# Early expert tiles take turned up products from weights that SyncE copies

### What does this kernel compute?

```python
def reference(x, ctx, mask, g_xattn, g_ffn, Wq, Wk, Wv, Wg, W1, W2, W3):     # x: (8, 256, 256)
    x = x + tanh(g_xattn) * attention(layernorm(x), ctx, ctx, mask, Wq, Wk, Wv)   # 16 heads of 16, causal
    z = layernorm(x)                          # 2048 tokens of 256
    top_vals, top_idx = top_k(z @ Wg, 2)      # 8 experts, two for each token
    weights = spread(softmax(top_vals), top_idx)
    for e in range(8):
        u, v = z @ W1[e], z @ W2[e]           # 256 -> 512
        out += ((u * sigmoid(u) * v) @ W3[e]) * weights[..., e]    # 512 -> 256
    return x + tanh(g_ffn) * out
```

### What does the change do?

The up products of the early tiles use the same turned form as the late tiles: weights in `w_up` are the stationary operand. SyncE copies each early tile's W1 and W2 blocks there, 512 KB at a time. `w_up` is allocated where the odd rounds' stacked queries and keys lay, so the first copies wait for the last scores. The four transposes of each early tile's hidden rows, ScalarE's copy of them and their bank go. ScalarE's and DVE's first copies into `w_up` for the late tiles wait for the early tiles' products. DVE's steps for the early tiles' places, slots, weights and experts move between rounds 5 and 6.

```diff
+        over_x_res = sb("over_x_res", [P, 2 * QT * D])
+        w_up = sb("w_up", [P, 2, 2, KC, H])
...
-        hidT_a = words(4 * D, H)
...
+            def up_weights_early(a):
+                e = sp.value_load(expert_a[0:1, a:a + 1], min_val=0, max_val=E - 1)
+                for half, (w_sb, used) in enumerate(((w1_sb, u_full_a), (w2_sb, uv_full_a))):
+                    if a >= 2:
+                        sp.wait_ge(used, a - 1)
+                    sp.dma_start(w_up[:, (a + 1) % 2, half, :, :].rearrange("p k h -> p (k h)"),
+                                 w_sb[:, bass.ds(e * (KC * H), KC * H)]).then_inc(w_near_a[half][a % 2], 16)
...
             one_round(B - 1, 1, nxt=False, ahead=False)
+            sp.wait_ge(expert_a_made, 1)
+            sp.wait_ge(w_exp, 16 * 3 * E)
+            sp.wait_ge(s_full, HEADS * B)
+            up_weights_early(0)
+            up_weights_early(1)
             one_round(B, 0, nxt=False, ahead=False)
+            for a in range(2, EARLY):
+                up_weights_early(a)
...
-            def products_early(a):
-                act.wait_ge(h_full_a, a + 1)
-                act.activation(hidT_a, ps_H_a[:, :], ACT.Copy).then_inc(h_out_a, 1)
...
# bring_w1, bring_w2, first: instead of w_exp
+                    act.wait_ge(u_full_a, EARLY - 1 + j)
+                    dve.wait_ge(uv_full_a, EARLY - 1 + j)
# ScalarE: sigmoid_early(4) ahead of bring_w1(1, 1); DVE: bring_w2(1, 1) behind the table's reading
...
             def hidden_early(a):
                 bank_a = (a + 1) % 2
+                if a >= 2:
+                    dve.wait_ge(y_full_a, a - 1)
...
# DVE's early steps: in round 5
                     if early == "slots":
                         if n == 6:
                             full_tiles(rest=False)
-                        if n == 8:
+                        if n == 12:
                             full_tiles(rest=True)
# in round 6 (before: places at 12 and slots at 14 of round 5, weights at 6 and experts at 12 of round 6)
+                        if n == 0:
+                            early_places()
+                        if n == 6:
+                            early_slots()
                         if n == 12:
+                            early_weights()
+                        if n == 14:
                             early_experts()
...
-            def hidden_in_early(a):
-                ...
-                for k in range(HC):
-                    ins = pe.transpose(ps_H_a[:, k * P:(k + 1) * P], hid_a[a % 2][:, k * P:(k + 1) * P], ident[:, :])
-            def up_early(a, half, ks=range(KC)):
+            def up_early(a, half, cs=range(HC)):
...
-                e = early_expert(a)
-                for k in ks:
-                    ins = pe.matmul(dst[(a + 1) % 2][:, :], rowsT_a[a % 2][:, k * P:(k + 1) * P],
-                                    w[:, bass.ds(e * (KC * H) + k * H, H)], start=k == 0, stop=k == KC - 1)
+                    pe.wait_ge(w_near_a[half][a % 2], 16 * (a // 2 + 1))
+                for c in cs:
+                    for k in range(KC):
+                        ins = pe.matmul(dst[(a + 1) % 2][:, c * P:(c + 1) * P], w_up[:, (a + 1) % 2, half, k, c * P:(c + 1) * P],
+                                        rowsT_a[a % 2][:, k * P:(k + 1) * P], start=k == 0, stop=k == KC - 1)
...
# down_early
-                    ins = pe.matmul(ps_Y_a[:, 0:D], hidT_a[:, k * P:(k + 1) * P],
+                    ins = pe.matmul(ps_Y_a[:, 0:D], hid_a[a % 2][:, k * P:(k + 1) * P],
```

More of the change, by code:

```diff
@@ L211, in flamingo_moe @@
         hid = sb("hid", [P, 2, H])
-        w_up = sb("w_up", [P, 2, 2, KC, H])
         y = [sb(f"y{i}", [P, D]) for i in range(2)]
@@ L230, in flamingo_moe @@
         ps_place, ps_table = bank[7], bank[7]
-        ps_U_a, ps_V_a, ps_Y_a, ps_X_a, ps_H_a = bank[0:2], bank[2:4], bank[6], bank[5], bank[4]
+        ps_U_a, ps_V_a, ps_Y_a, ps_X_a = bank[0:2], bank[2:4], bank[6], bank[5]
         ps_place_a, ps_table_a = ps_XQNL[:, QT * E:(QT + EARLY_TT + 1) * E], ps_XQNL[:, P:P + FIELDS * EARLY]
@@ L278, in flamingo_moe @@
         gathered_a = [sem(f"gathered_a{i}") for i in range(2)]
-        x_full_a, x_out_a, h_full_a, h_out_a = sem("x_full_a"), sem("x_out_a"), sem("h_full_a"), sem("h_out_a")
+        x_full_a, x_out_a, w_near_a = sem("x_full_a"), sem("x_out_a"), [[sem(f"w{m}_near_a{i}") for i in range(2)] for m in (1, 2)]
         u_full_a, uv_full_a, sig_made_a, u_used_a, hid_made_a = sem("u_full_a"), sem("uv_full_a"), sem("sig_made_a"), sem("u_used_a"), sem("hid_made_a")
@@ L691, in bring_w1 @@
                     act.wait_ge(expert_made, 1)
-                    act.wait_ge(w_exp, 16 * 3 * E)
+                    act.wait_ge(u_full_a, EARLY - 1 + j)
                 else:
@@ L700, in _ @@
             rows_early(2)
-            products_early(0)
             sigmoid_early(2)
@@ L707, in _ @@
             result_early(0)
-            products_early(1)
             result_early(1)
@@ L711, in _ @@
             sigmoid_early(3)
-            products_early(2)
             result_early(2)
@@ L715, in _ @@
             bring_w1(0, 0, first=True)
+            sigmoid_early(4)
             bring_w1(1, 1, first=True)
-            sigmoid_early(4)
-            products_early(3)
             result_early(3)
@@ L730, in _ @@
             copy_rows(0, 0)
-            products_early(4)
             copy_rows(1, 1)
@@ L1021, in one_round @@
                             full_tiles(rest=False)
-                        if n == 8:
+                        if n == 12:
                             full_tiles(rest=True)
+                    if early == "weights":
+                        if n == 0:
+                            early_places()
+                        if n == 6:
+                            early_slots()
                         if n == 12:
-                            early_places()
+                            early_weights()
                         if n == 14:
[L1027 to L1031, removed]
                             early_experts()
@@ L1125, in bring_w2 @@
                     dve.wait_ge(expert_made, 1)
-                    dve.wait_ge(w_exp, 16 * 3 * E)
+                    dve.wait_ge(uv_full_a, EARLY - 1 + j)
                 else:
@@ L1133, in _ @@
             bring_w2(0, 0, first=True)
-            bring_w2(1, 1, first=True)
             def field(f):
@@ L1145, in _ @@
             dve.wait_ge(table_read, 2)
+            bring_w2(1, 1, first=True)
             hidden_early(4)
@@ L1356, in rows_in_early @@
                 ins.then_inc(x_full_a, 1)
-            def hidden_in_early(a):
-                if a > 0:
-                    pe.wait_ge(h_out_a, a)
-                pe.wait_ge(hid_made_a, a + 1)
-                for k in range(HC):
-                    ins = pe.transpose(ps_H_a[:, k * P:(k + 1) * P], hid_a[a % 2][:, k * P:(k + 1) * P], ident[:, :])
-                ins.then_inc(h_full_a, 1)
             def early_expert(a):
                 return pe.value_load(expert_a[0:1, a:a + 1], min_val=0, max_val=E - 1)
-            def up_early(a, half, ks=range(KC)):
[L1370 to L1374, removed]
-                e = early_expert(a)
-                for k in ks:
-                    ins = pe.matmul(dst[(a + 1) % 2][:, :], rowsT_a[a % 2][:, k * P:(k + 1) * P],
-                                    w[:, bass.ds(e * (KC * H) + k * H, H)], start=k == 0, stop=k == KC - 1)
-                if KC - 1 in ks:
+            def up_early(a, half, cs=range(HC)):
+                dst = (ps_U_a, ps_V_a)[half]
+                if 0 in cs:
+                    if half == 0:
+                        pe.wait_ge(x_out_a, a + 1)
+                        if a >= 2:
+                            pe.wait_ge(hid_made_a, a - 1)
+                    pe.wait_ge(w_near_a[half][a % 2], 16 * (a // 2 + 1))
[3 more added lines that the diff above has]
+                                        rowsT_a[a % 2][:, k * P:(k + 1) * P], start=k == 0, stop=k == KC - 1)
+                if HC - 1 in cs:
                     ins.then_inc((u_full_a, uv_full_a)[half], 1)
@@ L1383, in down_early @@
                 if 0 in ks:
-                    pe.wait_ge(h_out_a, a + 1)
+                    pe.wait_ge(hid_made_a, a + 1)
                     if a > 0:
@@ L1427, in one_round @@
                             if early == "tiles":
-                                up_early(1, 1, (0,))
+                                up_early(1, 1, (0, 1))
                             if early == "choose":
@@ L1459, in _ @@
             one_round(B, 0, now=False, nxt=False, early="tiles")
-            up_early(1, 1, (1,))
+            up_early(1, 1, (2, 3))
             rows_in_early(2)
-            hidden_in_early(0)
             up_early(2, 0)
@@ L1474, in _ @@
             down_early(0, (2, 3))
-            hidden_in_early(1)
             up_early(2, 1)
@@ L1479, in _ @@
             up_early(3, 0)
-            hidden_in_early(2)
             up_early(3, 1)
@@ L1492, in _ @@
```

(2 more changed lines are left out.)

### What does the profiler show before the change?

The page is one execution under the profiler, slowest core; times in us unless marked ns, Lnnn a source line. Parts: engine busy times, 40 slices in busy tenths (PEclk is TensorE's granted clock), DMA queues, the critical chain, the costliest instruction groups (busy, mean ns, idle before and its releaser), DMA issues.

```text
span 470.6 us, 10673 instructions
## 1 busy us (share of the span) xinstructions
PE 442.2 (94%) x3372; PEld 365.3 (78%) x3373; DVE 306.5 (65%) x1008; ACT 248.3 (53%) x530; POOL 155.0 (33%) x160
## 2 busy tenths in 40 slices
PE   6999999999999989999898999999999999999990
PEld 5866767777767657667466699999999999999990
DVE  5288989898997988998779334444444444444430
ACT  2389797878877777888422333333333333333310
POOL 5120213121221212362222425454444544444331
PEclk9999999999999989999999999999999999999996
DMA  4857374756636472611202222233322223333221
GB/s 146 316 191 242 132 222 154 206 210 175 240 134 200 150 233 92 205 66 56 73 20 24 56 33 46 45 49 51 53 48 45 45 45 46 54 48 52 39 22 22
DMA packets 36597, 50.43 MB, mean 107 GB/s; under 512 B 3920, under 2 KB 22992, under 8 KB 36560
## 3 DMA queue, kind: packets, MB, share of 16 engines
q1 hardware_dynamic: 29024, 39.60, 25.8%
q0 software_dynamic: 7536, 10.36, 13.7%
HBM read 23.73 MB, written 9.44 MB: 70 GB/s over the span
## 4 chain that ended last, share of the span: by engine, by line
PE 55%; DVE 3%; issue 2%; DMA 1%; ACT 1%; POOLq 0%; POOL 0%; DVEq 0%; ACTq 0%
PE bank L1522 26%; PE bank L1530 12%; PE bank L1273 3%; PE bank L1377 3%; PE bank L1389 2%; PE bank L1287 2%; PE bank L1510 2%; PE bank L1488 2%; PE bank L1260 1%; PE bank L1203 1%; DMA out_rows<-y,scatter_row 1%; PE bank L1197 1%; PE bank L1345 1%; DVE probs L809 1%; PE bank L1322 1%
## 5 line engine op out<-in xcount | busy, mean ns | idle before, releaser
L1522 PE MATMUL bank<-rowsT,w_up 128*128 128x128 f32 x1088 | 132.4, 275 | 0.5 <-issue 0.5
L1522 PEld LDWEIGHTS bank<-rowsT,w_up 128*128 128x128 f32 x1088 | 129.3, 192 | 2.4 <-issue 0.7
L608 ACT ACTIVATE probs<-probs,neg_max 128x256 f32<-128x256 f32 x256 | 114.1, 503 | 11.4 <-DVE neg_max L809 10.8
L809 DVE CUSTOM_DVE_ANT_0 probs<-bank,penalty 128x256 f32<-128x256 f32 x256 | 95.9, 418 | 10.4 <-PE bank L1260 6.0
L552 POOL DMA_INDIRECT out_rows<-y,scatter_row x34 | 53.6, 1575 | 92.4 <-DVE y L1160 89.7
L1273 PE MATMUL bank<-ident,probs 128*128 128x128 f32 x512 | 79.2, 279 | 0.0
L1273 PEld LDWEIGHTS bank<-ident,probs 128*128 128x128 f32 x512 | 59.7, 143 | 16.8 <-issue 9.8
L727 ACT ACTIVATE rowsT<-bank 128x256 f32<-128x256 f32 x34 | 13.0, 383 | 111.6 <-PE bank L1510 111.6
L1530 PE MATMUL bank<-w_sb,hid 128*128 x272 | 64.2, 379 | 0.0
L817 DVE COPY probsT<-bank 128x512 f32<-128x512 f32 x64 | 44.1, 689 | 16.1 <-PE bank L1273 15.9
L1530 PEld LDWEIGHTS bank<-w_sb,hid 128*128 128x128 f32 x272 | 49.2, 190 | 5.3
(11 more groups left out here) (199 smaller groups left out, 527.4 us busy)
## 6 DMA issues: line engine op xcount, KB each, us to landing
w_sb<-in_L_ffn_W SPq DMA_DIRECT2D x24, 512.0 KB, 6.1
k_stack<-k_parts SPq DMA_DIRECT2D x32, 256.0 KB, 2.5
q_stack<-q_parts SPq DMA_DIRECT2D x32, 256.0 KB, 2.5
c_in<-in_ctx SPq DMA_DIRECT2D x8, 256.0 KB, 5.7
x_in<-in_x SPq DMA_DIRECT2D x8, 256.0 KB, 2.9
out_rows<-x_res SPq DMA_DIRECT2D x8, 256.0 KB, 2.2
xn_rows<-xn_b SPq DMA_DIRECT2D x8, 256.0 KB, 2.2
mask_in<-in_mask_BxS_ik SPq DMA_DIRECT2D x8, 128.0 KB, 4.4
```

Of the source, the lines that this page charges most:

```text
L608: ins = act.activation(probs[:, n % NSM, t, :], probs[:, n % NSM, t, :], ACT.Exp, bias=neg_max[:, n % NSM, t:t + 1], scale=-1.0)
L809: ins = dve.tensor_tensor_reduce(out=probs[:, n % NSM, t, :], in0=score_bank(b_par, n)[:, t * S:(t + 1) * S], in1=penalty[b_par][:, t, :], ...
L1522: ins = pe.matmul(dst[par][:, c * P:(c + 1) * P], w_up[:, par, half, k, c * P:(c + 1) * P], rowsT[:, par, k * P:(k + 1) * P], start=k == 0 ...
```

### How fast was the old version?

| what | us |
|---|---|
| median of 3 runs (472.54 to 473.74) | 472.79 |
| profiled execution, its own time | 472.33 |
| its span | 470.6 |
| TensorE busy (94% of the span) | 442.2 |
| DVE busy (65%) | 306.5 |
| ScalarE busy (53%) | 248.3 |
| GpSimd busy (33%) | 155.0 |
| chain of waits: share of TensorE | 55% |
| half an early up product (L1377, four pieces) at 251.26 us on that chain | 1.72 |
| the table product of the late tiles (L1488) at 254.94 us | 7.10 |

### Faster or slower?

Faster: a run takes 0.55% less time than it did.

The changed kernel takes 470.45 us (median of 20 runs, 468.14 to 474.70), the kernel before 473.02 us (20 runs, 471.63 to 476.10). The ratio is 0.9945, with a 95% interval of 0.9926 to 0.9964, so about 2.6 us faster. The spread of either kernel (4.5 and 6.6 us) is larger than the difference. In part it goes with TensorE's granted clock, which falls for some microseconds in some executions and not in others: the changed kernel's runs at a mean clock of 0.992 or 0.993 took 468.14 to 468.90 us, those at 0.984 or 0.985 took 470.22 to 473.46 us.

A forecast was written before the change was run, and what follows sets the result against it. TensorE was taken to set the pace from attention's end to the loop over tiles, DVE's slot bookkeeping close behind. Some 2.9 us saved less 0.5 us of delay, net 2.4 us, gave 470.4 us, range 468.8 to 472.7.

The forecast's parts named there:

- 2.9 us that TensorE saves in the early tiles: From attention's end to the loop: fewer transposes and issue gaps, 2.1 us to the table product plus 0.88, some 2.9 us.
- 0.5 us by which the weight copies hold back the row gathers: Early tiles: the first two megabytes of weight copies run while the first gathers fly; 0.5 us of delay.
- the four transposes for each early tile: Early tiles: five groups of four transposes of the hidden rows go, 0.44 us each, with ScalarE's copies.
- the bare expert-number loads ahead of the up products: Early tiles: loads showing as 0.77 and 0.78 us of issue behind the row copies go.
- TensorE stays the engine that sets the pace of this stage: Attention's end to the loop: TensorE nearly always on the chain of waits, DVE's slot bookkeeping close behind.
- allowed 0.45 us up to there: Up to the rank product: only about 0.45 us gained, since it cannot start before DVE's scan at 241.32.
- the prediction had them equal: Early tiles' up products: a half takes 1.79 us in turned form, as in the early form.
- the 3 to 5 us estimated: SyncE's ten early weight copies: 512 KB each lands in 3 to 5 us, from 2.5 us for 256 KB.
- "I count nothing" for DVE's moved steps: Rounds 5 and 6: DVE's moved early steps keep their sum, so nothing was counted.
- The strongest rival named: Early tiles: copies hold back gathers and arrive late at first and third tile, 2 us each; 474.3 us; slower 0.10.

### Why was the prediction right in sum and wrong in three of its terms?

The prediction said 470.4 us, from 2.9 us that TensorE saves in the early tiles less 0.5 us by which the weight copies hold back the row gathers. The measured time is 470.45 us.

- **Main cause: the turned products, 2.1 us.** That the four transposes for each early tile and the bare expert-number loads ahead of the up products go, and that TensorE stays the engine that sets the pace of this stage, was right. With the turned products alone the kernel took 470.89 us against 472.96 us. In the traces, the stretch from the last store of normalised rows to the loop's first up product went from 35.18 to 33.51 us, in every kernel with the turned form that kept the rest (33.51 to 33.53), and the fifth tile's transposes behind it (0.44 us) went too: 1.67 + 0.44 = 2.11 us. (From the loop's start to the end of the span, other differences of some 0.3 us between executions cover part of that 0.44: 201.55 us before, 201.15 to 201.46 us in five traces with the turned form.)
- **Mis-sized: 2.9 us for that saving.** 0.8 us of it is missing, and two costs account for that. First, the rank product needs DVE's scan. The prediction counted that wait and allowed 0.45 us up to there; 0.60 us came (8.02 us after the last store before, 7.42 after). But behind the wait stands the expert-number load for the rest of the first down product. Before, the scan was done in time and the load was hidden behind queued products; now TensorE waits for the scan (0.22 us at the rank product's weight load), and the load of the expert number stands bare, 0.53 us of issue. With that load left out the stretch fell from 33.51 to 32.99 us. Second, the two halves of a tile in turned form take 3.84 and 3.64 us (the fourth and the fifth tile) where the old form's pieces took 1.98 + 1.72 = 3.70 and 1.77 + 1.72 = 3.49 us: 0.14 and 0.15 us more, where the prediction had them equal. (In the third tile they are: 3.80 against 3.83 us.)
- **Wrong: the copies' 0.5 us of delay.** The second early rows' transposes did wait 0.39 us for their gather, but DVE's work on the last sequences ran through that time, and the stage with the first two megabytes of copies in it takes 15.80 us in both kernels. A copy of 512 KB lands in 4.5 us in the median (2.9 to 5.5), inside the 3 to 5 us estimated; the 256 KB copy behind that estimate is one between other buffers. One copy was late, 0.83 us at the third tile, because SyncE issues it behind its last stores; with that copy issued sooner the stretch stayed at 33.51 us, since the rank product then waits 0.24 us for DVE's scan.
- **Wrong: "I count nothing" for DVE's moved steps, because their sum stays.** The sum does not stay: the 19 moved steps take 4.59 us at the old places and 5.33 us at the new ones; two of the experts' steps take 1.04 and 0.78 us there instead of 0.31 and 0.17, and one other 0.28 instead of 0.88. And where they stand decides what TensorE waits for. Before, the slots' steps stood at the end of round 5, TensorE waited 1.59 us for DVE's row minima ahead of round 6's first scores, and the clock was at half afterwards, which cost 1.60 us on the chain. With the moves the wait is 0.63 us. In the pair of profiled executions, over the three stages between the stores of normalised rows from round 4 to round 7, this half gives 2.19 us (79.18 against 76.99 us): 1.60 by the clock, and 0.59 net by waits. Rounds 5 and 6 wait some 2.4 us less, and round 7 gives back 1.78 us (24.19 against 22.41 us), as TensorE there waits 1.00 us for DVE behind the longer experts' steps.
- **What the moves are worth in the median stays open.** Alone they measured 472.53 against 472.96 us, 0.43 us with an interval that reaches from 3.2 us faster to 0.1 us slower. Stages in which the clock did the same in both traces give a like figure: 28.23 against 26.83 us without a fall, 28.54 against 27.60 us with one, 22.41 against 24.19 us, 0.56 us in all. The clock can fall with them too; in the profiled execution of the moves alone it fell twice, and that execution took 476.39 us. What is shown is that they open the low end: runs at a mean clock of 0.990 or more came in 4 of 12 runs of the moves alone and in 11 of 32 runs of the whole change (468.14 to 468.90 us), and in none of 29 runs of the kernel before or 14 of the turned products alone.

So that the total agreed so closely is luck. The saving in the early tiles came out 0.8 us short and the 0.5 us of delay did not come, which leaves 0.3 us too little; the moves, counted as nothing, added about 0.4 us in the median.

The strongest rival named, that the copies hold back the gathers and come late themselves by 2 us at each of two tiles, did not come: 0.39 and 0.83 us of wait, neither of which reached the end.

### What carries over to other kernels?

Making an engine faster ahead of a wait uncovers what the queue used to hide: look for register loads behind the wait that it will now reach early, and load them ahead of it. When small steps of one engine move, don't add them up; look at which engine waits for the step behind them, at each of the old and new places. And when a kernel's runs spread by more than the change is worth, compare stages between fixed events of two traces, which here repeated to 0.02 us where the clock did not fall, and keep the clock's share apart.

### What did the hardware show that was not expected?

TensorE's granted clock fell to half after a few short waits: in the kernel before they were 0.96, 0.41, 0.20 and 1.59 us between 163 and 173 us, with work between them. Kernels that are the same up to round 7 met the fall in some executions and not in others, at two places, the ends of rounds 4 and 5: the changed kernel shows none in either of its two traces, and none with the third tile's weights issued sooner, but falls at both places with one register load less. The Trainium skill ("TensorE: Matmul & The Clock Gate", What's actually happening) has the clock at 1.2 or 2.4 GHz by how busy the engine has been recently; the trace agrees, with 0.50 and 1.00; the 2 us windows in between (0.79, 0.86) stand at the start and the end of a fall.

A DVE step on a few elements can last until the GpSimd operation beside it ends. Eight elements for each partition took 0.88 us in the kernel before, beside a GpSimd sum, and 0.28 us at the new place. Two lines of the kernel before's timeline:

```profile
159.24 1.28 POOL L494 TENSOR_TENSOR x_res<-x_res,xn_b 128x512 f32<-128x512 f32 x1 [5.14 <-DVE xn_b L824]
159.66 0.88 DVE L903 TENSOR_TENSOR base_a<-scan_a 128x8 f32<-128x8 f32 x1
```

Both end at 160.5 us. In the changed kernel the experts' step met one of GpSimd's one-hot operations instead, and took 1.04 us where it had taken 0.31, part of what round 7 gives back (a second of these steps, with one input, took 0.78 instead of 0.17 us beside a GpSimd operation that went on after it; why stays open):

```profile
194.81 1.47 POOL L462 TENSOR_TENSOR area<-count,slot_f_a 128x768 f32<-128x768 f32 x1
...
195.30 1.04 DVE L950 TENSOR_TENSOR reached_a<-tile_start,base_a 128x40 f32<-128x40 f32 x1
```

Both end at 196.3 us. The Trainium skill ("SBUF — State Buffer", Who interferes with whom) says that a DVE instruction with two inputs in SBUF contends with a GpSimd instruction that reads SBUF, and that the one that comes second is blocked; the trace agrees, 0.88 against 0.28 us and 1.04 against 0.31 us.
